# Attention signs and masks made over 2708 real columns instead of 2816 padded ones

**Profile.** One profiled execution on the slowest core, in us unless ns is written; L12 is line 12 of the kernel. 1 busy time (PEld: TensorE's weight loads), 2 busy tenths in 40 slices (PEclk: granted clock), 3 DMA queues, 4 the chain that ended last, 5 costly groups with the idle time before them and its releaser, 6 DMA issues.

```text
span 1561.5 us, 33170 instructions
## 1 busy us (share of the span) xinstructions
PE 1431.0 (92%) x14006; PEld 968.9 (62%) x14006; DVE 1120.3 (72%) x1853; ACT 807.2 (52%) x732; POOL 13.5 (1%) x24
## 2 busy tenths in 40 slices
PE   3996677799999999999999999979999999999996
PEld 2543556544444444444444444537999999999996
DVE  4717777688633333588667777569999999999996
ACT  4645577733300000133201122288899999999970
POOL 0010000000000000000000000001000000000000
PEclk9999798899999999999999999999999999999998
DMA  2375999522130000000001111264230330330210
GB/s 94 103 244 193 292 315 270 127 75 94 55 115 27 27 27 27 14 0 0 27 28 54 54 52 62 75 216 152 58 94 20 76 94 9 87 94 2 57 39 19
DMA packets 137485, 135.38 MB, mean 87 GB/s; under 512 B 104988, under 2 KB 105186, under 8 KB 132236
## 3 DMA queue, kind: packets, MB, share of 16 engines
q1 hardware_dynamic: 137088, 131.68, 28.5%
q10 hardware_dynamic: 288, 2.10, 0.3%
HBM read 91.77 MB, written 34.05 MB: 81 GB/s over the span
## 4 chain that ended last, share of the span: by engine, by line
PE 84%; DVE 6%; DMA 5%; issue 2%; ACT 1%; POOL 0%; SPq 0%; DVEq 0%; ACTq 0%; POOLq 0%
PE PS L529 27%; PE PS L1348 27%; PE PS L461 18%; DMA arena<-arena 5%; PE PS L560 4%; PE PS L438 3%; DVE rows L1103 2%; PE PS L1266 2%; PE PS L1296 1%; PE PS L1311 1%; PE PS L1315 1%; DVE small L997 1%; DVE arena L1186 1%; DVE small L1181 1%; PE PS L1255 0%
## 5 line engine op out<-in xcount | busy, mean ns | idle before, releaser
L1348 PE MATMUL PS<-arena,rows 128*128 128x130 f16 x7744 | 459.7, 224 | 15.0 <-DVE rows L1103 15.0
L1348 PEld LDWEIGHTS PS<-arena,rows 128*128 128x128 fp8e5 x7744 | 458.4, 99 | 16.5 <-DVE rows L1103 16.2
L910 ACT ACTIVATE rows<-arena,small 128x2816 int8<-128x2816 f32 x176 | 448.1, 2626 | 12.6 <-DVE rows L1106 7.0
L529 PE MATMUL PS<-rows,arena 128*128 128x512 f16 x1936 | 422.9, 380 | 5.4 <-DVE rows L363 3.4
L529 PEld LDWEIGHTS PS<-rows,arena 128*128 128x128 bf16 x1936 | 188.3, 98 | 231.1 <-DVE rows L363 3.9
L461 PE MATMUL PS<-arena 128*128 128x512 f16 x1320 | 298.6, 382 | 0.7 <-ACT arena L406 0.7
L461 PEld LDWEIGHTS PS<-arena 128*128 128x128 f16 x1320 | 127.5, 99 | 144.2 <-issue 4.4
L390 ACT ACTIVATE small<-small 128x1 f32<-128x1 f32 x88 | 17.9, 203 | 328.3 <-DVE small L315 328.2
L474 DVE TENSOR_SCALAR arena<-neigh_code 128x2816 bf16 (+1 forms) x44 | 71.2, 1618 | 128.0 <-PE PS L529 128.0
L1103 DVE SCALAR_TENSOR_TENSOR rows<-rows,small,neigh_code 128x704 int32<-128x704 int32 x176 | 158.6, 938 | 3.9 <-PE PS L1348 3.7
L1106 DVE SCALAR_TENSOR_TENSOR rows<-rows,neigh_code 128x704 int32<-128x704 int32 x176 | 144.5, 880 | 1.5 <-PE PS L1348 1.5
(11 more groups left out here) (163 smaller groups left out, 1163.2 us busy)
## 6 DMA issues: line engine op xcount, KB each, us to landing
rows<-in_adj SPq DMA_DIRECT2D x21, 1354.0 KB, 7.9
arena<-f_rows SPq DMA_DIRECT2D x8, 1408.0 KB, 10.6
self_rows<-arena SPq DMA_DIRECT2D x22, 256.0 KB, 2.0
arena<-self_rows SPq DMA_DIRECT2D x22, 256.0 KB, 2.6
x_rows<-rows SPq DMA_DIRECT2D x22, 256.0 KB, 2.0
h_rows<-arena SPq DMA_DIRECT2D x22, 256.0 KB, 2.0
arena<-h_rows SPq DMA_DIRECT2D x22, 256.0 KB, 2.7
arena<-x_rows SPq DMA_DIRECT2D x8, 704.0 KB, 7.9
```

The costliest lines, as they stand in the source:

```text
L529: ins = pe.matmul(PS[:, 6 + s, :], blk[:, s, j, :], Y[:, j, part, :], start=j == 0 and part == 0, stop=j == NT - 1 and part == 1)
L910: act.activation(signs[:, s % SRING, :], frow[h % 2][:, :], ACT.Sign, bias=nf2[:, h, j:j + 1], scale=-1.0).then_inc(S("l_sign"), 1)
L1348: ins = pe.matmul(PS[:, b, :].rearrange("p (s c) -> p s c", s=2)[:, :, c:c + OC], near8[:, unit(h, part, j) % RING, i * P:(i + 1) * P], pi ...
```

**Old kernel.**

| what | value |
|---|---|
| time, median of 3 | 1565.16 us (1564.95 to 1566.83) |
| profiled execution, its own time | 1563.31 us |
| profiled execution, span | 1561.5 us |
| TensorE (PE) busy | 1431.0 us, 92% |
| VectorE (DVE) busy | 1120.3 us, 72% |
| ScalarE (ACT) busy | 807.2 us, 52% |
| mean granted TensorE clock | 0.968 |

**Computes.**

```python
Wh = jnp.einsum('nd,hdo->hno', x, W)
f1 = jnp.einsum('hno,ho->hn', Wh, a1)
f2 = jnp.einsum('hno,ho->hn', Wh, a2)
e = jax.nn.leaky_relu(f1[:, :, None] + f2[:, None, :], negative_slope=0.2)
e = jnp.where(adj[None, :, :] > 0, e, NEG_INF)
attention = jax.nn.softmax(e, axis=-1)
h_prime = jnp.einsum('hnm,hmo->hno', attention, Wh)
out = jax.nn.elu(h_prime)
x = x + jnp.transpose(out, (1, 0, 2)).reshape(x.shape[0], HEADS * OUT_DIM)
```

**Modification.** Sign and masks are written for columns 0 to 2707 alone (`N // 4` = 677 words of 704). The slots of the masks were written in full before; now the columns from 2708 to 2815 of the eight slots are cleared once on VectorE, before the attention. TensorE's work is as it was.

```diff
@@ ScalarE, the attention's signs
-                    act.activation(signs[:, s % SRING, :], frow[h % 2][:, :], ACT.Sign,
+                    act.activation(signs[:, s % SRING, 0:N], frow[h % 2][:, 0:N], ACT.Sign,
                                    bias=nf2[:, h, j:j + 1], scale=-1.0).then_inc(S("l_sign"), 1)
@@ VectorE, the attention's masks
+            used = N // 4
...
                 if part == 0:
-                    dve.scalar_tensor_tensor(Mi[:, u % RING, :], Si[:, s, :], code[:, h, j:j + 1], Vi[:, j, :],
+                    dve.scalar_tensor_tensor(Mi[:, u % RING, 0:used], Si[:, s, 0:used], code[:, h, j:j + 1], Vi[:, j, 0:used],
                                              ALU.bitwise_and, ALU.bitwise_and).then_inc(S("l_mask"), 1)
                 else:
-                    dve.scalar_tensor_tensor(Mi[:, u % RING, :], Si[:, s, :], -1, Vi[:, j, :],
+                    dve.scalar_tensor_tensor(Mi[:, u % RING, 0:used], Si[:, s, 0:used], -1, Vi[:, j, 0:used],
                                              ALU.bitwise_xor, ALU.bitwise_and).then_inc(S("l_mask"), 1)
...
+            dve.memset(masks[:, :, N:NP].bitcast(i32), 0).then_inc(S("pads"), 1)
             for t in range(3, NT):
                 heads_out(t)
```

**After the run.** New time over old: 0.9929, so faster.

| what | before | after |
|---|---|---|
| time, median | 1565.16 us (5 runs, 1562.25 to 1568.27) | 1554.51 us (5 runs, 1549.59 to 1556.67) |
| ratio | | 0.9929, 95% interval 0.9907 to 0.9951 |
| profiled execution, its own time | 1563.31 us | 1556.67 us |
| profiled execution, span | 1561.5 us | 1555.0 us |
| mean granted TensorE clock | 0.968 | 0.968 |

The kernel became faster by 0.7%, 10.65 us between the medians. The forecast was 1561.2 us, with a range of 1556.5 to 1564.3 us.

The account below looks back on a forecast made before the run. TensorE was taken to set the attention's pace until 1548 us, its matmul floor unchanged; gaps save 3.6 us, and one or two clock falls of 1.6 us may return. Likeliest 1561.2 us, 8 times in 10 between 1556.5 and 1564.3.

Parts of the forecast that it names:

- shorter gaps: Attention, seven TensorE waits for VectorE's last four masks: masks 4 to 21 save 0.5 us a head, 3.6 us over seven.
- falls of its clock: Windows with a gap: some have granted clock 0.91, costing 1.6 us each; shorter gaps may bring one or two back.
- savings that are off the path: Attention: ScalarE's shorter signs, some 100 ns each, and VectorE's masks other than 4 to 21 shorten no gap.
- ScalarE is off the path: Attention: ScalarE saves some 100 ns a sign but runs up to 24 signs ahead, with no VectorE wait for it listed.
- The way to a slower kernel: Attention: shifted phase brings the clock down after four more gaps, 4 x 1.6 us less 3.6 us, about 1568 us.

**Why the prediction was wrong.**

The mechanism was forecast rightly in the main, and the size of one term far too low. The prediction had three parts: shorter gaps of TensorE, falls of its clock behind them, and savings that are off the path.

**Shorter gaps: right.** Each head has 22 masks of a first part and 22 of a second. From the second head on TensorE waited once a head, seven times in all, for the last four masks of the first part. The prediction said that only masks 4 to 21 of that part shorten the gap, by 18 x 29 ns, 3.6 us over seven heads. The gaps shrank from 15.0 to 11.4 us. With only these 18 masks of each head's 44 shortened (and the signs short) the kernel had the whole gain, 1554.8 us against 1564.0 us and the same 466.31 us of attention. With only these put back to full width it had none, 1564.1 us against 1563.2 us for the kernel before in the same comparison. What the other masks save is spent in waits of VectorE, most of them for TensorE.

**Falls of the clock: seen, but mis-sized; this is the step that failed.** The prediction priced a fall at 1.6 us, which is right (the same 968 matmuls take 58.46 us instead of 56.87 us), and let shorter gaps bring back "one or two". But 1565.2 - 1561.2 = 4.0 us, its likeliest gain, holds only a quarter of one: 3.6 us plus 0.4 us. The trace before had three falls behind seven gaps, and the trace after has none: 4.8 us, more than the gaps themselves. Together 3.6 + 4.8 = 8.4 us, which is what the attention's length shows (474.71 to 466.31 us).

**The main cause, stated outright.** The change shortens seven waits of TensorE for VectorE's masks from 2.13 to 1.63 us, and with them the three falls of TensorE's clock to its lower level disappear that followed such waits: 3.6 + 4.8 = 8.4 us. Eight traces were taken: of the kernel before, the kernel after and the six kernels of the experiments. In them gaps of 2.13 us or more were followed by a fall in 14 of 31 cases, and gaps of 1.87 us or less in none of 22. The executions that were only timed agree with the traced ones: the mean granted clock was 0.970 over five of the kernel after and 0.971 over eight with only the 18 masks a head and the signs short, both with gaps of 1.6 us, and 0.966 to 0.967 in every kernel whose trace has falls. And shorter gaps alone, 3.6 us, would be a ratio of 0.9977, outside the measured 0.9907 to 0.9951. The level is half of full speed: behind such a gap a window of 2 us in the trace before shows a granted clock of 0.50, the 1.2 GHz level, and 21 matmuls, where windows of 2 us at the full clock show 38:

```profile
1276.00:1278.00 2.00, 2.00 (x21) 2.00 (x19) 2.00 (x4) 2.00 (x1) 0.00 (x0) 0.50 1.39 222
```

The Trainium skill, page "TensorE: Matmul & The Clock Gate", section "Part 1: The HAM clock gate", says that the gate knows only half and full rate and watches activity over stretches that run free of the program. The trace agrees on the two levels, with 0.50 and 1.00. That gaps of the same 2.13 us sometimes bring a fall and sometimes don't would fit the second statement, but no run here shows it. The falls are not scattered either: in all four traces with gaps of 2.13 us they follow the third and the fifth gap and one of the last two, though the attention began anywhere from 1074.2 to 1078.8 us. Why these gaps is open. DMA traffic doesn't tell them apart: in the 7.9 us behind the first, second and fourth gap of the kernel before it was 280 to 285 GB/s with the full clock, and behind the third and fifth 280 and 282 GB/s with a granted clock of 0.78.

What is counted here is that falls go with the longer gaps. Whether the length of the gaps decides or their spacing (58.5 us instead of 59.0 or 60.6 us) was not tested apart. The kernel with short masks and signs of full width has both kinds of gap in one execution: its four gaps of 1.62 to 1.87 us had no fall, and two of its three gaps of 2.26 and 2.74 us had one. That speaks for the length only weakly, since the two were again the third and the fifth.

**"ScalarE is off the path": right for the signs alone, wrong for what the masks are worth without them.** The prediction gave the signs' saving no worth, because ScalarE runs ahead and no wait of VectorE for it was listed. With the signs alone shortened nothing changed (ratio 0.9999), as forecast. But with the masks alone shortened nothing changed either (1.0000, interval 0.9985 to 1.0016), where the prediction would have had the whole gain. ScalarE worked without a pause from 1112 to 1470 us in the kernel before and needed 59.6 us a head, against 59.0 us for TensorE with its gap. As soon as the masks bring the latter to 58.5 us, ScalarE is the slower one: VectorE's work ahead of the last masks waits for its copies, and a gap grew to 2.74 us. The signs' saving of 88 ns each brings ScalarE to 57.7 us of work a head, and in the kernel after it has about 0.75 us to spare in most heads. Neither part is worth anything measurable alone; together they are worth 0.7%. That no row of the trace before showed VectorE waiting for ScalarE meant that it was not the limit yet, not that there was room.

**The rest of the distance, 2.3 us, is no larger than the scatter.** 1565.16 - 8.4 = 1556.8 us would still have been at the edge of the stated range, 1556.5 to 1564.3 us; the measured 1554.5 us is 2.3 us lower. Later executions of the kernel before had medians of 1563.2 and 1564.0 us, so the 1565.16 us was on the high side, and the difference between medians is then 8.7 to 9.5 us. The prediction's range left too little for a full return of the falls and for this scatter together.

**The way to a slower kernel** that the prediction named, four more falls, did not come: no trace shows one behind a gap of 1.63 us.

**What to carry to other kernels.**

Before a saving on one engine is priced, compare each engine's time per period, not only the waits: an engine that never pauses and is within 1% of the pace, as ScalarE was here, can be the next limit, and two savings that are worth nothing apart can be worth something together. Where an engine is held by another at one point of a period, only work behind that point and ahead of the wait counts. Where waits of TensorE are followed by a lower clock, count the lost matmuls behind them as a term of its own, up to all of it.

**What the runs showed of the hardware.**

- A gap of 2.13 to 2.22 us on TensorE after more than 50 us of unbroken matmuls was followed by a fall of its clock to the 1.2 GHz level in 12 of 28 cases; each fall cost 1.59 us. The 28 are seven gaps in each of four traces, and the pattern is nearly the same in all four.
- A mask of 677 words took 23 ns less than one of 704 by its own duration but 28 ns less from start to start in a run of masks back to back; the gap shrank by the second, 18 x 28 ns = 0.50 us.
